# Causal masks of an attention stage: a float32r identity and mask table in place of bfloat16 ones

## The edit

The identity and the table that `causal_bounds` multiplies become float32r tiles, which VectorE copies at the start of the first MLA phase from the float32 identity and from a table now held in float32. The bfloat16 identity goes, with its memset and its select on GpSimd. TensorE waits once for the copies. The masks' number, shapes, places in the program and waits stay as they were.

```diff
-    pool.memset(T.ident_bf[:, :], 0.0)
...
-    for m in (T.ident, T.ident_bf):
-        pool.affine_select(out=m[:, :], in_=m[:, :], compare_op=ALU.not_equal, fill=1.0, base=0,
-                           pattern=[[-1, P]], channel_multiplier=1)
+    pool.affine_select(out=T.ident[:, :], in_=T.ident[:, :], compare_op=ALU.not_equal, fill=1.0, base=0,
+                       pattern=[[-1, P]], channel_multiplier=1)
...
             dve.wait_ge(T.made, 1)
+            if L:
+                dve.tensor_copy(T.ident_r[:, :], T.ident[:, :])
+                dve.tensor_copy(T.neg_r[:, :, :], T.neg[:, :, :])
             dve.tensor_copy(T.base[:, :], T.regions[:, :]).then_inc(S.cleared, 1)
...
                 h, heads, t = UNITS[v]
+                if L and b == 0 and v == 0:
+                    pe.wait_ge(S.cleared, 2)
                 for half in range(2):
                     pe.wait_ge(S.mx_done[half], nu(b, v) - 1)
-                    pe.matmul(heads_of(mxp[half], v)[:, :, t * P:(t + 1) * P], T.ident_bf[:, :], T.neg[:, 0:heads, :],
+                    pe.matmul(heads_of(mxp[half], v)[:, :, t * P:(t + 1) * P], T.ident_r[:, :], T.neg_r[:, 0:heads, :],
                               start=True, stop=False, skip_group_check=True)
...
-        T.ident, T.ident_bf = sb("ident", [P, P]), sb("ident_bf", [P, P], BF16)
-        T.neg = sb("neg", [P, 4, P], BF16)
+        T.ident = sb("ident", [P, P])
+        T.neg = sb("neg", [P, 4, P])
+        T.neg_r = sb("neg_r", [P, 4, P], F32R)
+        T.ident_r = sb("ident_r", [P, P], F32R)
```

## The program it belongs to

```python
x = x + 0.5 * ffn(layernorm(x))
x = x + attn(layernorm(x))
x = x + 0.5 * ffn(layernorm(x))

def ffn(x):
    x = x + mla_attention(rmsnorm(x))      # 16 heads of 8, T = 256 tokens
    return x + moe(rmsnorm(x))             # 4 experts, the best one for each token

def mla_attention(x):
    q, k, v = ...                          # k, v from a latent of 64, rotary q and k
    scores = einsum('bhqd,bhkd->bhqk', q, k) / sqrt(8)
    scores = where(tril(ones(T, T)), scores, -inf)
    return einsum('bhqk,bhkd->bhqd', softmax(scores), v) @ Wo
```

## The kernel as it stood

| | before |
|---|---|
| median of three runs | 1171.1 us (1168.54 to 1177.42) |
| the profiled execution | 1171.71 us, span in the profile 1170.0 us |
| TensorE matmul (PE) busy | 1024.7 us, 88% |
| TensorE weight load (PEld) busy | 725.4 us, 62% |
| VectorE (DVE) busy | 794.9 us, 68% |
| ScalarE (ACT) busy | 682.2 us, 58% |
| GpSimd (POOL) busy | 637.1 us, 54% |
| mean granted TensorE clock | 0.93 of full speed |
| chain of work that ended last | PE 67%, DVE 13%, issue 8%, ACT 5%, POOL 4%, DMA 2% |
| masks (line 857) in that chain | 5% |

### Profiler output for the unedited kernel

How to read it: one execution, slowest core, us unless ns; L and a number is a source line. 1 busy time by engine, 2 the same in 40 slices (tenths; PEclk the granted TensorE clock), 3 DMA queues, 4 the chain that set the end, 5 groups by cost and what they waited for, 6 DMA issues and landing times.

```text
span 1170.0 us, 27649 instructions
## 1 busy us (share of the span) xinstructions
PE 1024.7 (88%) x9036; PEld 725.4 (62%) x9096; DVE 794.9 (68%) x2362; ACT 682.2 (58%) x1893; POOL 637.1 (54%) x1206
## 2 busy tenths in 40 slices
PE   3899999998749957999999998489999999874995
PEld 2566767676537745777777776246666766653774
DVE  3578888887224436888888886367888888722443
ACT  4167767776512216888888887116777677651221
POOL 6378988886514551112212212537898888651455
PEclk9999999999759988999999999559999999975998
DMA  5334552342054622000000000131344334215461
GB/s 154 88 100 111 159 153 75 87 103 68 35 207 141 222 84 56 1 2 0 0 0 0 0 2 1 36 74 41 73 103 103 80 83 98 68 38 205 138 226 64
DMA packets 54152, 95.84 MB, mean 82 GB/s; under 512 B 5966, under 2 KB 38170, under 8 KB 54032
## 3 DMA queue, kind: packets, MB, share of 16 engines
q1 hardware_dynamic: 47120, 77.27, 24.4%
q0 software_dynamic: 6912, 17.06, 3.9%
HBM read 36.23 MB, written 25.03 MB: 52 GB/s over the span
## 4 chain that ended last, share of the span: by engine, by line
PE 67%; DVE 13%; issue 8%; ACT 5%; POOL 4%; DMA 2%; SPq 0%; ACTq 0%; DVEq 0%; POOLq 0%
PE mla_mxp L869 7%; PE moe_hp L1186 7%; PE moe_yp L1195 6%; PE mla_ov L891 6%; DVE mla_mx L666 5%; PE mqa_ptp L1601 5%; PE mla_mxp L857 5%; PE mqa_ov L1616 4%; PE mqa_s L1585 3%; PE mla_st L845 3%; PE mla_misc L782 3%; PE mqa_misc L1641 3%; ACT mqa_pr L1414 2%; PE mqa_q L1607 2%; PE mla_misc L786 2%
## 5 line engine op out<-in xcount | busy, mean ns | idle before, releaser
L666 DVE TENSOR_REDUCE mla_mx<-mla_mxp 128x2 f32<-128x512 f32 (+1 forms) x384 | 246.4, 682 | 51.2 <-PE mla_mxp L869 47.6
L505 ACT ACTIVATE mla_pr<-mla_st 128x512 f32<-128x512 f32 x384 | 208.2, 594 | 120.5 <-PE mla_st L845 120.0
L433 POOL TENSOR_SCALAR_AFFINE_SELECT mla_pr<-mla_pr 128x256 f32<-128x256 f32 (+1 forms) x384 | 180.0, 486 | 60.6 <-ACT mla_pr L505 54.7
L1414 ACT ACTIVATE mqa_pr<-mqa_s,mqa_nmax 128x256 f32<-128x256 f32 x256 | 118.1, 484 | 0.6
L869 PE MATMUL mla_mxp<-stack 60*128 60x256 f32 (+1 forms) x1024 | 112.2, 319 | 0.0
L857 PE MATMUL mla_mxp<-neg,ident_bf 128*128 128x256 bf16 (+1 forms) x324 | 90.0, 313 | 22.2 <-DVE mla_mx L666 18.2
L891 PE MATMUL mla_ov<-mla_pr,va 128*32 128x256 f32 (+1 forms) x2048 | 103.7, 346 | 6.3 <-POOL mla_pr L433 6.1
L869 PEld LDWEIGHTS mla_mxp<-stack 60*128 60x128 f32 x1024 | 75.5, 195 | 48.2 <-issue 38.6
L1122 DVE TENSOR_SCALAR moe_h<-moe_hp,moe_w 128x512 f32<-128x512 f32 x44 | 32.9, 748 | 104.8 <-PE moe_hp L1186 104.8
L1421 ACT ACTIVATE mqa_pt<-mqa_ptp 128x512 f32<-128x512 f32 x128 | 78.1, 610 | 36.8 <-PE mqa_ptp L1601 35.7
L845 PE MATMUL mla_st<-stack 62*128 62x256 f32 (+1 forms) x1024 | 92.7, 279 | 6.8 <-ACT mla_pr L505 6.8
(11 more groups left out here) (193 smaller groups left out, 2230.8 us busy)
## 6 DMA issues: line engine op xcount, KB each, us to landing
stack<-mla_parts SPq DMA_DIRECT2D x128, 256.0 KB, 4.5
moe_rows<-sorted_rows SPq DMA_DIRECT2D x20, 784.0 KB, 4.8
moe_w<-in_experts SPq DMA_DIRECT2D x22, 578.0 KB, 5.9
sorted_rows<-spare SPq DMA_DIRECT2D x8, 784.0 KB, 4.0
X<-middle SPq DMA_DIRECT2D x3, 512.0 KB, 6.2
moe_rows<-sorted_rows SPq DMA_DIRECT2D x2, 528.0 KB, 5.1
sorted_rows<-mla_rows,mla_pos POOLq DMA_INDIRECT x64, 2.7
middle<-moe_o,moe_ids POOLq DMA_INDIRECT x44, 3.6
```

The lines of the kernel that those rows point to most:

```text
L433: ins = pool.affine_select(out=view, in_=view, compare_op=ALU.is_ge, fill=0.0, base=0, pattern=[[0, heads], [1, P]], channel_multiplier=-1)
L505: act.activation(pr[:, 2 * v + half, :], st[half][:, :], ACT.Exp, scale=MSCALE)\
L666: dve.tensor_reduce(mx[b % 2][:, t, half * HH + h:half * HH + h + heads], heads_of(mxp[half], v), AX.X, ALU.max, negate=True).then_inc(S.m ...
L1414: ins = act.activation(pr[:, h % PR4, t, :], sp_[p % 2][m][:, t * SEQ:(t + 1) * SEQ], ACT.Exp, bias=nmax[:, h, t:t + 1], accum_out=sums[:, ...
```

## Measured

The edit cost 1.8% of the run time.

| | before | after |
|---|---|---|
| median | 1174.2 us (1168.5 to 1177.4, 4 runs) | 1193.4 us (1192.4 to 1201.0, 4 runs) |
| ratio | | 1.0178, 95% interval 1.0140 to 1.0217 |
| the profiled execution, its span | 1171.71, 1170.0 us | 1193.95, 1192.2 us |

The kernel became slower by about 19 us, and by 22 us between the two profiled executions. First the parts of the page after that answer to the table of before: busy times, and the granted clock in 40 slices.

A forecast was written before the change was run, and what follows sets the result against it. The MLA phases were taken as bound by a loop of TensorE and VectorE through the masks. Longer loads add 17 us over 192 pairs, two thirds on the path, 12 us: 1183 us predicted, between 1167 and 1198.

The forecast's parts named there:

- A float32r matmul streams like a bfloat16 one, only the load grows.: MLA masks: streaming of 256 or 512 columns takes the same; the weight load goes from 104 to 195 ns.
- A pair of masks should cost about 90 ns more: MLA masks: estimated extra time per pair from unhidden float32r loads, 17 us for 192 pairs.
- two thirds of 17 us on the path: MLA phases: some pairs run while the chain is on VectorE or in filling and emptying, leaving 12 us.
- The price of a load in the open: Read from the chain's L786 and L782 records: about 45 ns of each don't depend on columns, the load not hidden.
- The rival, that equal types would give back 0.1 us in each unit,: Plain scores' loads, 0.21 us late behind masks: some 0.1 us back in 192 units, about 1158 us; faster by over 1%: 0.12.
- The copies at the start: Setup copies of identity and table: under 1 us on VectorE, with as much saved on GpSimd.

## Review

### Why the kernel became slower, and what the prediction missed

The larger part of the loss is TensorE at the half clock for longer than before, the smaller part the longer weight load of the float32r masks. In the profiled executions 22.2 us were lost. A step here is the time between two transposes of the row maxima, one for each sequence. About 9 us of the loss is the weight load: 0.24 us in each steady step of a sequence (16.82 in place of 16.58 us, the same in every phase profiled with float32r masks, and gone in the phases with bfloat16 ones), 0.4 us in each of a phase's last two steps where no half clock disturbs, and some 0.7 us in each filling; 2 x (12 x 0.24 + 2 x 0.4 + 0.7) = 8.8. The other 13 us are the clock: where the two MLA phases fill (22.1 and 23.5 us in place of 17.4 and 17.6 between the first two transposes of the row maxima, at a clock of 0.50 in place of 0.77 in the second phase), and in the first phase's tail (34.5 us at 0.85 in place of 29.6 at 1.00). By the medians, 19 us apart, that leaves about 10 us for the clock. The loss does not follow the number of float32r masks: in the first four sequences of each phase alone they lost 13 us, in the other twelve alone 15 us, 28 together, where in all sixteen they lost 19.

Point by point:

- **A float32r matmul streams like a bfloat16 one, only the load grows.** This held. The mean load for a mask went from 104 to 205 ns, as forecast from the loads of the plain scores (195 ns); and two masks of 256 columns that followed each other without a wait went from 0.22 to 0.23 us in the chain, so the streaming did not slow down. By the Trainium skill, "TensorE: Matmul & The Clock Gate", section "Weight-path perf modes — Fast Weight Load (FWL) and DoubleRow", the fast load is on for 128 weights of a type other than FP32; the trace agrees, if float32r is counted with FP32.

- **"A pair of masks should cost about 90 ns more", with two thirds of 17 us on the path.** This step failed in size: it is 40 ns a pair in the steady steps, 0.24 us for six, and the loads' part came to under 9 us where 12 were forecast. The price of a load in the open was read from float32 projections (160 ns a record of 128 columns against 275 of 256) and carried over to masks. That reading was not firm either: after the change the same records of 256 columns took 258 ns (1.03 us for four), with no wait ahead of them. What the price left out is what the following loads were doing. In three of the six pairs the loads of the plain scores waited before (0.21 to 0.42 us), and the longer mask load filled that wait: with two mask loads grown from 0.21 to 0.30 us, the loads of the scores started 0.44 us after the masks' in place of 0.42. In the three pairs without such a wait about 0.1 us each was added (0.30 to 0.39 and 0.45 to 0.55 us in the chain), and one of these three got it back in a wait a little later.

- **The clock was left out.** This is the term that is missing from the sum, and it is the larger part. The page before shows the half clock in the two slices that end at 790 us, where the second MLA phase begins to fill, and the forecast gave no price to a change there. With the copies of the tables alone, and bfloat16 masks, one execution filled both phases in 22.7 us, in place of 17.6 at the same work in the second, so the clock makes 5 us in a filling without any float32r mask. With float32r masks and 24 bfloat16 masks added in each phase, the filling of the second phase fell from 23.5 to 19.9 us as the clock in it rose from 0.50 to 0.74. So the forecast of 1183 us, slower by over 1%, was on the right side and the measured time inside its range, but by a sum with one term too large and one absent. The side was luck in part: the loads alone, 9 us or 0.75%, would have left the kernel within 1%.

- **The rival, that equal types would give back 0.1 us in each unit,** did not come. The idle time before the loads of the plain scores fell from 48.2 to 43.3 us in all, but it was filled by the longer loads of the masks, and the steady steps became longer, by 0.24 us in the mean. The 1158 us given for this rival count two thirds of the 19 us that 0.1 us in 192 units make, without saying so.

- **The copies at the start** cost nothing that shows: with them, two more for bfloat16 tables and all masks left in bfloat16, the ratio was 1.0008 (0.9982 to 1.0033).

What stays open: why float32r masks leave the clock low. It is not a fixed effect of their type, since three of eight profiled fillings with bfloat16 masks were long too (22.7 to 22.8 us); with float32r masks, and at most six matmuls added, it was eight of eight. A float32r matmul of two columns, with its load, ahead of each bfloat16 mask also gave long fillings (22.6 and 23.8 us), but this does not tell the loads from chance. That float32r masks tip a place that stands on the edge fits this count and the times: the changed kernel's four times lie at 1192.4 us and above, where the loads alone would give some 1183 to the median before. The half clock in the tails, a phase's last two steps, came in eight of the ten phases with float32r masks there (steps of 16.5 to 18.1 us in place of 14.8; four of the eight are of kernels with masks written again in the filling), and in one of eight with bfloat16 masks there. A few more executions could shift these shares. One execution of a kernel here says little under 10 us: times of the kernel before went from 1168.5 to 1183.5 us.

### What to carry to other kernels

Cost a wider weight type first by its load, and then look at what the following loads were waiting for: a longer load that fills such a wait is nearly free (0.02 us for a pair here), one whose followers did not wait is not (0.1 us). Then look where the granted clock falls or rises, here at the filling and emptying of a pipeline: with a change of some tens of ns a pair, eight of eight profiled fillings were at the half clock for most or all of a step, against three of eight without it, and that cost about 5 us each. Mark such stretches by an instruction that comes once per step and compare the steps one by one, since neither the busy shares nor the median time tells the two causes apart.

### What the runs showed of the hardware that was not expected

Where the clock rises is not fixed. In the second MLA phases profiled with no matmul added, it rose for good 8 to 9 us after the first transpose of the row maxima, or stayed at half speed to the second, 23 us on, with the same number of matmuls. Both were seen with bfloat16 masks, the late rise alone with float32r ones. In the first phase of the changed kernel it rose after some 9 us, fell back within a few us, and rose again near the second transpose, 22 us on. It stands at one of its two levels: over the second phase's filling the change had 0.50 throughout, and the step behind it 0.98. By the Trainium skill, "TensorE: Matmul & The Clock Gate", section "Part 1: The HAM clock gate (the “warmup” mystery)", half and full speed are the two states to be seen, the half one being the default; the traces agree on the two states.

A warning for readers of such pages: the first record of the clock can come late. In the trace of before the clock reads 1.00 from the start, yet in its timeline a mask of 256 columns takes 0.40 us at 53 us and 0.28 us at 60 us:

```profile
53.69 0.40 PE L857 MATMUL mla_mxp<-neg,ident_bf 128*128 128x256 bf16 x1 [0.20 <-DVE mla_mx L666]
...
60.14 0.28 PE L857 MATMUL mla_mxp<-neg,ident_bf 128*128 128x256 bf16 x1 [0.31 <-DVE mla_mx L666]
```

In the second filling of the same trace, where the clock is on record, such a mask takes 0.40 us at 783.75 us, at 0.50, and 0.28 us at 790.40 us, at 1.00. So the first filling was at the half clock too, up to some 57 us. The durations of one kind of matmul tell the clock where its record is missing.
